# A convolution's first tap and four PSUM copies moved from VectorE to ScalarE

### What is the reference?

```python
mu = x.mean(-1, keepdims=True)
var = ((x - mu) ** 2).mean(-1, keepdims=True)
xn = (x - mu) * lax.rsqrt(var + 1e-05) * norm_w + norm_b
xz = jnp.einsum('bld,pd->blp', xn, in_proj_w)
xi, z = (xz[..., :DI], xz[..., DI:])                 # DI = 512
xc = lax.conv_general_dilated(jnp.swapaxes(xi, 1, 2), conv_w, (1,), [(DC - 1, 0)], feature_group_count=DI,
                              dimension_numbers=('NCH', 'OIH', 'NCH'))      # DC = 4 taps
xc = jax.nn.silu(jnp.swapaxes(xc + conv_b[None, :, None], 1, 2))
xp = jnp.einsum('bli,pi->blp', xc, x_proj_w)
delta = jax.nn.softplus(xp[..., :1] * dt_w[:, 0] + dt_b)
dA = jnp.exp(delta[..., None] * A)                                # 16 states
dB = delta[..., None] * Bp[:, :, None, :] * xc[..., None]
h = dA_t * h + dB_t                                               # over time
y = jnp.einsum('bdn,bn->bd', h, C_t) + xc * D_skip
out = x + (y * jax.nn.silu(z)) @ out_proj_w.T
```

### What was edited?

The first tap of the second group's four convolutions (scale by a weight, add a bias, from PSUM to SBUF) becomes an activation of ScalarE with a per-channel scale and bias; VectorE does the other three taps. ScalarE does two of these ahead of the decays of slot 4, one in their middle, one behind them. The copies of the transposed u of chunks 4 to 7, the second group's, move from VectorE to ScalarE, at places between its slots. Semaphores and counts follow.

```diff
+        def convolved(g, c):
+            return NC * DC + (c + 1) * (DC - 1) if g else (c + 1) * DC
+        def conv_bank(g, c):
+            return bank(7 - c % 2 if g else EARLY_BANKS[c])
...
-                if e.idx in (2, 3):
+                if e.idx > 1:
                     pe.wait_ge(ut_act, count(e.idx - 1))
                 else:
-                    pe.wait_ge(ut_dve, count(e.idx + 1 if e.idx < 2 else e.idx - 1))
+                    pe.wait_ge(ut_dve, count(e.idx + 1))
...
+            def tap_first(c):
+                act.wait_ge(inproj_ready, count(2 * NC + c + 1))
+                if c:
+                    act.wait_ge(y_seed, count(c))
+                    act.wait_ge(u_first, count(c))
+                w = c * DC + DC - 1
+                act.activation(xc[:, ring_x(1, c)], conv_bank(1, c), ACT.Identity,
+                               scale=vec[:, VEC_CONVW + w:VEC_CONVW + w + 1],
+                               bias=vec[:, VEC_CONVB + c:VEC_CONVB + c + 1]).then_inc(first_tap, 1)
...
             slot(3)
-            slot(4)
+            tap_first(0)
+            tap_first(1)
+            for n in range(HN // 2):
+                decay(4, n)
+            tap_first(2)
+            for n in range(HN // 2, HN):
+                decay(4, n)
+            tap_first(3)
             for c in range(NC):
                 silu_xc(1, c)
...
             copy_gates(1, 3, 6)
+            copy_ut(4, 7)
             slot(8)
             slot(9)
             silu_gates(1)
+            copy_ut(5, 6)
             slot(10)
             slot(11)
+            copy_ut(6, 7)
             copy_yz(0, 0, 7)
...
-            for sl in range(12, NSLOT - 1):
-                slot(sl)
+            slot(12)
+            slot(13)
+            copy_ut(7, 7)
+            slot(14)
...
-                dve.wait_ge(inproj_ready, count(g * 2 * NC + c + 1))
-                if g and c:
-                    dve.wait_ge(y_seed, count(c))
-                    dve.wait_ge(u_first, count(c))
-                    dve.wait_ge(pr_ready, count(1))
-                for back in range(DC):
+                if g:
+                    dve.wait_ge(first_tap, count(c + 1))
+                else:
+                    dve.wait_ge(inproj_ready, count(c + 1))
+                for back in range(g, DC):
...
-                if hu == 28:
-                    copy_ut(4, 7)
-                if hu == 35:
-                    copy_ut(5, 6)
-                if hu == 41:
-                    copy_ut(6, 7)
...
-                if hu == 50:
-                    copy_ut(7, 7)
```

More of the change, by code:

```diff
@@ L292, in build @@
         conv_step, xc_ready = sem("conv_step", DVE), sem("xc_ready", ACTE)
+        first_tap = sem("first_tap", ACTE)
         z_silu = sem("z_silu", ACTE)
@@ L738, in turn_input @@
                     pe.wait_ge(x2_ready, count(GT))
-                    pe.wait_ge(ut_dve, count(NG * NC - 2))
+                    pe.wait_ge(ut_act, count(NG * NC - 2))
                 else:
@@ L829, in _ @@
                 if hu == 12:
-                    in_proj(1, 2, 7, (conv_step, (NC + 1) * DC))
+                    in_proj(1, 2, 7, (conv_step, convolved(1, 0)))
                 if hu == 13:
-                    in_proj(1, 3, 6, (conv_step, (NC + 2) * DC))
+                    in_proj(1, 3, 6, (conv_step, convolved(1, 1)))
                 if hu == 16:
-                    turn_u(3, 6, (conv_step, (NC + 4) * DC))
+                    turn_u(3, 6, (conv_step, convolved(1, 3)))
                 if hu in (16, 17, 18, 19):
-                    x_proj(1, hu - 16, 7, (conv_step, (NC + 3) * DC))
+                    x_proj(1, hu - 16, 7, (conv_step, convolved(1, 2)))
                 if hu == 21:
@@ L851, in _ @@
                 if hu == 40:
-                    turn_u(6, 7, (ut_dve, 3))
+                    turn_u(6, 7, (ut_act, 3))
                 if hu == 43:
-                    turn_gated(0, 0, 7, (ut_dve, 5))
-                    turn_gated(0, 1, 6, (ut_dve, 4))
+                    turn_gated(0, 0, 7, (ut_act, 5))
+                    turn_gated(0, 1, 6, (ut_act, 4))
                 if hu == 44:
@@ L1031, in silu_xc @@
             def silu_xc(g, c):
-                act.wait_ge(conv_step, count((g * NC + c) * DC + DC))
+                act.wait_ge(conv_step, count(convolved(g, c)))
                 act.activation(xc[:, ring_x(g, c)], xc[:, ring_x(g, c)], ACT.Silu).then_inc(xc_ready, 1)
+            def tap_first(c):
[7 more added lines that the diff above has]
+                               bias=vec[:, VEC_CONVB + c:VEC_CONVB + c + 1]).then_inc(first_tap, 1)
             def silu_gates_of(g, tt, k):
@@ L1412, in convolve @@
                 acc = xc[:, ring_x(g, c)].rearrange("p (s t) -> p s t", s=SG)
-                inner = bank(7 - c % 2 if g else EARLY_BANKS[c]).rearrange("p (s t) -> p s t", s=SG)
-                dve.wait_ge(inproj_ready, count(g * 2 * NC + c + 1))
-                if g and c:
-                    dve.wait_ge(y_seed, count(c))
-                    dve.wait_ge(u_first, count(c))
-                    dve.wait_ge(pr_ready, count(1))
-                for back in range(DC):
+                inner = conv_bank(g, c).rearrange("p (s t) -> p s t", s=SG)
+                if g:
[3 more added lines that the diff above has]
+                for back in range(g, DC):
                     tap = DC - 1 - back
@@ L1425, in convolve @@
                     else:
-                        dve.wait_ge(conv_step, count((g * NC + c) * DC + back))
+                        if back > g:
+                            dve.wait_ge(conv_step, count(convolved(g, c) - DC + back))
                         dve.scalar_tensor_tensor(acc[:, :, back:], inner[:, :, 0:L - back], w, acc[:, :, back:],
```

### Where does the old version spend its time?

How to read it: one execution, slowest core, us unless ns; L and a number is a source line. 1 busy time by engine, 2 the same in 40 slices (tenths; PEclk the granted TensorE clock), 3 DMA queues, 4 the chain that set the end, 5 groups by cost and what they waited for, 6 DMA issues and landing times.

```text
span 442.5 us, 8143 instructions
## 1 busy us (share of the span) xinstructions
PE 383.0 (87%) x2607; PEld 240.8 (54%) x2612; DVE 359.3 (81%) x744; ACT 265.2 (60%) x574; POOL 292.8 (66%) x322
## 2 busy tenths in 40 slices
PE   4899999989989997967888899986889968979784
PEld 1566766757666754534444464543557644547443
DVE  1568978788898789397999985897797799998886
ACT  1176699669768944598517646858323644236554
POOL 0055647465665722299946787899997999985810
PEclk9999999999999999999999999999999999999969
DMA  6961101010100000077000010663000000000001
GB/s 212 393 256 50 47 3 50 1 50 2 49 1 1 3 0 1 4 209 196 2 0 0 1 27 1 151 153 78 0 1 0 3 0 0 1 1 1 12 25 59
DMA packets 22764, 22.64 MB, mean 51 GB/s; under 512 B 1058, under 2 KB 20258, under 8 KB 22212
## 3 DMA queue, kind: packets, MB, share of 16 engines
q1 hardware_dynamic: 22164, 21.65, 15.8%
q10 hardware_dynamic: 560, 0.49, 0.3%
HBM read 21.02 MB, written 1.12 MB: 50 GB/s over the span
## 4 chain that ended last, share of the span: by engine, by line
PE 42%; DVE 17%; issue 17%; POOL 13%; ACT 5%; DMA 4%; DVEq 0%; SPq 0%; POOLq 0%; PEldq 0%; ACTq 0%
POOL both L1743 8%; PE ps L500 7%; PE ps L703 6%; PE ps L694 6%; DVE both L1461 4%; PE ps L469 4%; PE ps L452 3%; PE ps L564 3%; PE ps L487 2%; DVE both L1293 2%; DMA both<-bounce 2%; PE ps L530 2%; PE ps L721 2%; PE ps L517 2%; POOL both L1731 1%
## 5 line engine op out<-in xcount | busy, mean ns | idle before, releaser
L1743 POOL TENSOR_TENSOR both<-both 128x1024 f32<-128x1024 f32 x64 | 150.6, 2375 | 21.1 <-DVE both L1461 20.7
L1461 DVE TENSOR_TENSOR_SCAN both<-both,ps 128x1024 f32<-128x1024 f32 x64 | 144.1, 2275 | 17.5 <-PE ps L694 8.5
L1696 POOL TENSOR_SCALAR both<-both,rden 128x256 f32<-128x256 f32 x128 | 61.6, 496 | 62.9 <-DVE rden L1300 62.9
L1083 ACT ACTIVATE both<-delta,a_neg 128x504 f32<-128x504 f32 x120 | 74.2, 702 | 40.1 <-DVE both L1461 40.0
L703 PEld LDWEIGHTS ps<-con,both 128*128 128x128 f32 x512 | 54.9, 141 | 62.3 <-POOL both L1743 40.1
L694 PE MATMUL ps<-both 64*128 64x512 f32 x256 | 72.3, 641 | 11.9 <-DVE both L1461 10.4
L703 PE MATMUL ps<-con,both 128*128 128x128 f32 x512 | 69.9, 279 | 14.0 <-POOL both L1743 13.8
L952 ACT ACTIVATE both<-both,negmax 128x256 f32<-128x256 f32 x128 | 63.3, 498 | 17.7 <-DVE negmax L1293 17.7
L1293 DVE CUSTOM_DVE_ANT_0 both<-ps,both 128x256 f32<-128x256 f32 x128 | 47.0, 418 | 6.7 <-PE ps L452 5.5
L500 PE MATMUL ps<-both 128*128 128x512 f32 x64 | 33.8, 653 | 7.8 <-DMA both<-in_ctx_t 6.4
L469 PE MATMUL ps<-con,both 128*128 128x128 f32 x256 | 38.1, 275 | 0.0
(11 more groups left out here) (139 smaller groups left out, 609.1 us busy)
## 6 DMA issues: line engine op xcount, KB each, us to landing
both<-bounce SPq DMA_DIRECT2D x16, 512.0 KB, 5.8
both<-in_ctx_t SPq DMA_DIRECT2D x8, 512.0 KB, 3.5
both<-in_wg SPq DMA_DIRECT2D x1, 1024.0 KB, 8.5
both<-in_wu SPq DMA_DIRECT2D x1, 1024.0 KB, 11.3
both<-in_wd SPq DMA_DIRECT2D x1, 1024.0 KB, 13.2
win_sb<-in_win SPq DMA_DIRECT2D x1, 1024.0 KB, 15.1
resid<-in_x SPq DMA_DIRECT2D x1, 896.0 KB, 6.6
both<-in_wkv SPq DMA_DIRECT2D x1, 512.0 KB, 3.6
```

The lines of the kernel that those rows point to most:

```text
L1083: act.activation(da[sl % 2].rearrange("p (a s n t) -> p a s n t", a=GT, n=HN, s=2)[:, :, :, n, 1:L], delta[:, idx % RING_X].rearrange("p ( ...
L1461: dve.tensor_tensor_scan(h_sb[:, hu % RING_H], da[e.slot % 2][:, e.tt * HU:(e.tt + 1) * HU], bank(2 * (hu % 2), 2), 0.0, ALU.mult, ALU.add ...
L1696: pool.tensor_scalar(s, s, rden[:, u, q:q + 1], 1.0, ALU.mult, ALU.mult).then_inc(normed, 1)
L1743: pool.tensor_tensor(g_sb[:, hu % RING_G].rearrange("p (n s t) -> p s n t", n=HN, s=2), h_sb[:, hu % RING_H].rearrange("p (s n t) -> p s n ...
```

### How fast was the old version?

| | before |
|---|---|
| three runs, median (range) | 444.6 us (443.12 to 447.07) |
| profiled execution, its span | 442.5 us |
| TensorE busy | 383.0 us (87%) |
| VectorE busy | 359.3 us (81%) |
| GpSimd busy | 292.8 us (66%) |
| ScalarE busy | 265.2 us (60%) |
| VectorE's 64 scans | 144.1 us, 2275 ns each |
| GpSimd's 64 weighings | 150.6 us, 2375 ns each |
| mean granted TensorE clock | 0.991 |

### What was predicted before the run?

VectorE was taken to bound the kernel between 222 and 246 us. First taps 1.9 us plus last copy 0.6 us made 2.5 us off 444.6, so 442.1 us, between 439.9 and 444.4 us.

### Did it help?

Faster: a run takes 0.53% less time than it did.

| | before | after |
|---|---|---|
| 13 runs each, median (range) | 444.42 us (442.74 to 447.07) | 441.73 us (441.15 to 444.65) |
| ratio after / before | | 0.9947, 95% interval 0.9924 to 0.9970 |
| profiled execution, its span | 442.5 us | 439.9 us |
| VectorE busy | 359.3 us | 354.7 us |
| ScalarE busy | 265.2 us | 270.4 us |

The kernel became 0.5% faster by the ratio, 2.7 us by the medians; the interval allows 1.3 to 3.4 us.

The account below looks back on a forecast made before the run.

Parts of the forecast that it names:

- the larger term: Second group's four convolutions on VectorE: moving their first taps to ScalarE nets 1.9 us at the scan starting at 245.67 us.
- The first convolution loses 0.6 us: ScalarE finishes slot 3 at 222.8 us, so its tap ends near 223.5 us; VectorE's own ended at 222.9.
- The other three gain 0.83 us each: Second group's remaining three convolutions: each finds its first tap ready from ScalarE and gains 0.83 us.
- The gain is carried by TensorE and GpSimd: Behind the convolutions, TensorE and later GpSimd pace work to about 330 us and start 1.9 us earlier.
- Three of the copies are worth nothing, the last 0.6 us because it stands in an unbroken run of VectorE: Three copies lie where TensorE or GpSimd paces, worth nothing; the last, at 354.77 us on VectorE, is worth 0.6 us.
- ScalarE would hold slot 4's decays behind a late projection: Slot 4's scans wait; losing half of 4.96 us of decays would end near 444.7 us; no separate chance given.

### Why the prediction came out, and where one step failed

The prediction was 442.1 us; the median was 441.73 us. The main cause is the one it named for the larger term: VectorE bounded the kernel while it ran the second group's four convolutions between the scans, and the first taps that ScalarE took over shortened that stretch from 31.10 to 29.16 us. With the taps moved and the copies left on VectorE the kernel took 441.69 us, as much as with both.

- **The first convolution loses 0.6 us.** Right. ScalarE was still in the decays of slot 3, so its tap came late and VectorE idled 1.35 us for it, to save 0.80. With that one tap left on VectorE the stretch took 28.57 us, 0.59 us less (the kernel's median, 441.02 us, has an interval that overlaps the whole change's).
- **The other three gain 0.83 us each.** Right: the scan behind each moved up by 0.85 us, and the sum of all four was 1.94 us, for 1.9 predicted. The tap took 0.76 us on ScalarE and not the 0.60 of a plain copy, which mattered nowhere but in the first.
- **The gain is carried by TensorE and GpSimd.** Right: from the scan behind the fourth convolution to the first product of the feed-forward layer it was 145.95 us before and 146.00 after.
- **Three of the copies are worth nothing, the last 0.6 us because it stands in an unbroken run of VectorE.** The first half was right: up to the scan behind the last copy's place the work moved up by 0.57 us, and that is this one copy. On ScalarE the four copies delayed nothing either: with them alone moved it was 146.02 and 145.96 us from the scan behind the fourth convolution to the first product of the feed-forward layer, and 145.95 before. The last copy is the step that failed, and it is worth nothing either. Its removal brought the next scan 0.57 us forward, but five instructions later VectorE runs a small scaling (two columns, the scales of gate and up) that lasts until GpSimd's weighing under way ends: 1.53 us with the copy ahead of it, 2.14 us without, the end at GpSimd's pace both times. An unbroken row of busy VectorE was read as VectorE's own work; 1.3 us of it was a wait inside an instruction. With that scaling put behind the next scan, the scan came 2.03 us earlier, and the first product of the feed-forward layer 0.60 us (the kernel's median was 440.83 us, again with an overlapping interval).
- **ScalarE would hold slot 4's decays behind a late projection.** This was the way to a slower kernel, and it did not happen: those decays still waited 6.62 us for VectorE's scan. (Its price had a slip: half of 4.96 us on top of 442.1 us is 444.6 us, not 444.7.)

That a predicted 2.5 us lies near the measured 2.7 is in part luck: the traces show 1.94 us of the moved work, and 0.34 us lie outside the span of the trace. The rest is not shown to come from the change. The spans of the two profiles differ by 2.6 us: the one after was 0.85 us ahead early and lost 1.68 us to a stretch with TensorE's clock at 0.50 before the scans, the one before lost 1.5 us to such a stretch at its end. The kernel before, profiled once more with the clock at 1.00 there, took 49.3 us from the first product to the end instead of 50.9. Runs of one mean clock do not settle it: at 0.996 the spans have medians of 440.8 us for the kernel before (13 runs timed beside the taps alone) and 439.5 us for the taps alone (5 runs), 1.3 us apart and not 1.9, and where the low clock fell in runs without a profile is not on record. The copies alone measured 443.08 us once and 443.52 us once, against 444.3 and 444.0 for the kernel before beside them; the second is no difference clear of noise (ratio 0.9999), and the traces of both show none up to the feed-forward layer.

### What carries over to other kernels?

Moving work to an idle engine pays only where the busy engine is the one that others wait for, and only if the idle engine reaches the work in time: place it by when its producer and its program order let it start, and leave behind the one piece that would come late (here the first tap, 0.6 us). Read a long duration of a tiny instruction as a wait, look which engine's instruction ends with it, and treat the row of busy time around it as paced by that engine. For effects under one per cent, compare distances between the same instructions in two traces, since a stretch of low clock elsewhere moved the whole time here by as much (1.5 to 1.7 us).

### What was not expected of the hardware?

- A VectorE scaling of 128x2 elements, which took 0.21 us when GpSimd was idle (at 400.35 us in the profile before), takes as long as GpSimd's instruction under way lets it. It ended at 361.07, 360.00 and 359.39 us in three kernels, and GpSimd's instruction at 361.05, 359.97 and 359.36. No semaphore ties the two. A scaling of one column just ahead of it (359.27 us in the profile before), under the same weighing, took 0.15 us. The Trainium skill (page "SBUF — State Buffer", section "Who interferes with whom") says that a VectorE `tensor_scalar` can, in a two-port mode, need the pair of SBUF ports that VectorE shares with GpSimd, and that whichever of the two issues second is blocked until the other is through; the trace agrees in all three cases. That the ports are the reason, and not something else that the two engines share, no run here takes apart.
- A stretch at half the granted clock (0.50, 1.2 GHz) costs by where it falls. Around 174 to 177 us, where VectorE then waited for TensorE, it cost 1.7 us in the profile after and in the repeated profile of the kernel before. Around 209 to 212 us, while VectorE went from scan to scan, it cost nothing that shows: with the copies alone moved VectorE was 0.37 us ahead of the kernel before at 183 us, and 0.35 us ahead at the three scans at 214 us. Around 422 to 428 us it cost some 1.5 us.
